# Inputs laid out by partition on the host, and adjacency tiles ahead of the node rows

### Which function is being tuned?

```python
def _L0_gnn_ref(adjacency, features, W, attn):      # N 2048, features 256
    h = features @ W
    s1 = h @ attn[:256, 0]
    s2 = h @ attn[256:, 0]
    e = jax.nn.leaky_relu(s1[:, None] + s2[None, :], negative_slope=0.2)
    e = jnp.where(adjacency > 0, e, NEG_BIG)
    return jax.nn.elu(jax.nn.softmax(e, axis=1) @ h)

def _L1_gnn_ref(h_source, h_target, edge_mask, ...):  # 8 heads of 32
    hs, ht = layer_norm(h_source, ...), layer_norm(h_target, ...)   # then masked by node
    q, k, v = ht @ Wq + bq, hs @ Wk + bk, hs @ Wv + bv              # split in heads, q / sqrt(32)
    logits = jnp.where(edge_mask[None] != 0, jnp.einsum('thd,shd->hts', q, k), NEG)
    ctx = jnp.einsum('hts,shd->thd', jax.nn.softmax(logits, axis=-1), v).reshape(T, D)
    ht = layer_norm(ht + mask(ctx @ Wo + bo), ln2_scale, ln2_bias)
    return ht + jax.nn.gelu(ht @ W1) @ W2

h = jnp.maximum(_layernorm(x), 0.0)
x = x + _L0_gnn_ref(adj, h, L0_gnn_W, L0_gnn_attn)
h = jnp.maximum(_layernorm(x), 0.0)
x = x + _L1_gnn_ref(h, L1_gnn_h_target, adj, nodemask, nodemask, ...)
```

### Which lines change?

The host gives x, the weights and the target rows with the partition as the first axis, so that a partition's data is one contiguous piece. Small inputs are stacked: the two first layer norm rows, three column vectors, the key and value weights, and four late rows. The value bias row is one of the late rows, and its reader waits for them. The strips of single values go. Three adjacency tiles are issued ahead of the wait for the projections, where there were two, and the node rows behind it. A spacer in on-chip memory shrinks by 256 columns.

```diff
-PAST_EARLY = 362
+PAST_EARLY = 106
-        ln1s, ln1b, bvr = (sb(n, [P, D]) for n in ("ln1s", "ln1b", "bvr"))
-        ln1s_col, ln1b_col, bq_col = (sb(n, [P, KC]) for n in ("ln1s_col", "ln1b_col", "bq_col"))
+        affine_rows, affine_cols = sb("affine_rows", [P, 2, D]), sb("affine_cols", [P, 3, KC])
-        ln2s, ln2b, bor = (sb(n, [P, D]) for n in ("ln2s", "ln2b", "bor"))
+        last_rows = sb("last_rows", [P, 4, D])
+        ln2s, ln2b, bor, bvr = (last_rows[:, i, :] for i in range(4))
-        LATE = 4 * 16
+        LATE = 2 * 16
...
-                sp.dma_start(x_tile[:, t % X_SLOTS, :], x[t * P:(t + 1) * P, :]).then_inc(x_loaded[t % X_SLOTS], 16)
+                sp.dma_start(x_tile[:, t % X_SLOTS, :], x[:, t, :]).then_inc(x_loaded[t % X_SLOTS], 16)
...
-                sp.dma_start(x_in_rows[:, first:end, :], x[first * P:end * P, :].rearrange("(t p) d -> p t d", p=P)).then_inc(x_in[g], 16)
+                sp.dma_start(x_in_rows[:, first:end, :], x[:, first:end, :]).then_inc(x_in[g], 16)
...
-            load_weight(w0, W0, w0_in)
-            for i in range(2):
-                sp.dma_start(att[:, i, :], attn0[i * D:(i + 1) * D, :].rearrange("d o -> o d").broadcast_to([P, D])).then_inc(w0_in, 16)
+            sp.dma_start(w0[:, :, 0:D], W0).then_inc(w0_in, 16)
+            sp.dma_start(att[:].rearrange("p i d -> p (i d)"), attn0.rearrange("n o -> o n").broadcast_to([P, 2 * D])).then_inc(w0_in, 16)
             for g in range(2, len(X_GROUPS)):
                 load_group(g)
-            sp.dma_start(node_rows_i[0:33, :], nodemask.rearrange("(a n) -> a n", a=1).broadcast_to([33, N])).then_inc(node_rows_in, 16)
-            sp.dma_start(target_rows[:], h_target.rearrange("(t p) d -> p t d", p=P)).then_inc(target_in, 16)
-            load_row(ln1s, ln1_scale, target_in)
-            load_row(ln1b, ln1_bias, target_in)
-            load_col(node_i, nodemask, node_in)
-            load_col(ln1s_col, ln1_scale, key_value_in)
-            load_col(ln1b_col, ln1_bias, key_value_in)
-            load_weight(wk, Wk, key_value_in)
-            load_weight(wv, Wv, key_value_in)
+            sp.dma_start(target_rows[:], h_target).then_inc(target_in, 16)
+            sp.dma_start(affine_rows[:], ln1_rows.broadcast_to([P, 2, D])).then_inc(target_in, 16)
+            sp.dma_start(key_value[:], Wkv).then_inc(key_value_in, 16)
+            sp.dma_start(affine_cols[:], ln1_cols).then_inc(key_value_in, 16)
             load_adj(0)
-            load_col(bq_col, bq, query_in)
-            load_weight(wq, Wq, query_in)
-            load_row(bvr, bv, query_in)
+            sp.dma_start(node_i[:], node_cols).then_inc(node_in, 16)
+            sp.dma_start(wq[:], Wq).then_inc(query_in, 16)
             load_adj(1)
+            load_adj(2)
             for t in range(X_SLOTS):
                 load_x(t)
             sp.wait_ge(A_proj, PAIRS)
-            load_row(bkr, bk, bias_in)
-            load_adj(2)
+            sp.dma_start(bkr[:], bk.rearrange("(a d) -> a d", a=1).broadcast_to([P, D])).then_inc(bias_in, 16)
+            sp.dma_start(node_rows_i[0:33, :], nodemask.rearrange("(a n) -> a n", a=1).broadcast_to([33, N])).then_inc(node_rows_in, 16)
             for t in range(3, NT):
                 load_adj(t)
...
                 if t == 6:
                     sp.wait_ge(bias_made, BIASED)
-                    sp.dma_start(wo[:], Wo.rearrange("(c p) n -> p c n", p=P)).then_inc(late_in, 16)
-                    for dst, v in ((ln2s, ln2_scale), (ln2b, ln2_bias), (bor, bo)):
-                        sp.dma_start(dst[:], v.rearrange("(a d) -> a d", a=1).broadcast_to([P, D])).then_inc(late_in, 16)
+                    sp.dma_start(wo[:], Wo).then_inc(late_in, 16)
+                    sp.dma_start(last_rows[:], late_rows.broadcast_to([P, 4, D])).then_inc(late_in, 16)
...
-            sp.dma_start(w1[:], W1.rearrange("(c p) n -> p c n", p=P)).then_inc(ffn_in, 16)
-            sp.dma_start(w2[:], W2.rearrange("(c p) n -> p c n", p=P)).then_inc(ffn_in, 16)
+            sp.dma_start(w1[:], W1).then_inc(ffn_in, 16)
+            sp.dma_start(w2[:], W2).then_inc(ffn_in, 16)
...
-            pool.wait_ge(query_in, 48)
+            pool.wait_ge(key_value_in, 32)
...
+                dve.wait_ge(late_in, LATE)
                 dve.wait_ge(C_unscaled, unscaled_before)
...
+    def by_partition(a):
+        return np.ascontiguousarray(a.reshape((-1, P) + a.shape[1:]).swapaxes(0, 1))
```

More of the change, by code:

```diff
@@ L78, with build @@
 EARLY_ROUNDS = 4
-def build(nc, x, adj, nodemask, W0, attn0, h_target, ln1_scale, ln1_bias, Wq, bq, Wk, bk, Wv, bv, Wo, bo,
-          ln2_scale, ln2_bias, W1, W2, out):
+def build(nc, x, adj, nodemask, node_cols, W0, attn0, h_target, ln1_rows, ln1_cols, Wkv, Wq, bk, Wo, late_rows, W1, W2, out):
     ctx = ExitStack()
@@ L101, in build @@
         minus_half = sb("minus_half", [P, NT])
-        ln1s, ln1b, bvr = (sb(n, [P, D]) for n in ("ln1s", "ln1b", "bvr"))
-        ln1s_col, ln1b_col, bq_col = (sb(n, [P, KC]) for n in ("ln1s_col", "ln1b_col", "bq_col"))
+        affine_rows, affine_cols = sb("affine_rows", [P, 2, D]), sb("affine_cols", [P, 3, KC])
+        ln1s, ln1b = (affine_rows[:, i, :] for i in range(2))
+        ln1s_col, ln1b_col, bq_col = (affine_cols[:, i, :] for i in range(3))
         node_i, node = sb("node_i", [P, NT], I32), sb("node", [P, NT])
@@ L137, in build @@
         node_rows_i = sb("node_rows_i", [P, N], I32, node_only)
-        wk, wv = (sb(n, [P, KC, D], scope=node_only) for n in ("wk", "wv"))
+        key_value = sb("key_value", [P, 2, KC, D], scope=node_only)
+        wk, wv = (key_value[:, i, :, :] for i in range(2))
         node_only.close()
@@ L294, in load_weight @@
-            def load_weight(dst, w, arrived):
-                sp.dma_start(dst[:, :, 0:D], w.rearrange("(c p) n -> p c n", p=P)).then_inc(arrived, 16)
+                sp.dma_start(x_tile[:, t % X_SLOTS, :], x[:, t, :]).then_inc(x_loaded[t % X_SLOTS], 16)
             def load_group(g):
                 first, end = X_GROUPS[g]
-                sp.dma_start(x_in_rows[:, first:end, :], x[first * P:end * P, :].rearrange("(t p) d -> p t d", p=P)).then_inc(x_in[g], 16)
+                sp.dma_start(x_in_rows[:, first:end, :], x[:, first:end, :]).then_inc(x_in[g], 16)
@@ L380, in queries @@
                     after(pool, Q_affine, n)
-                    pool.tensor_tensor(target_rows[:], target_rows[:], row[:].rearrange("p (o d) -> p o d", o=1).broadcast_to(wide), op).then_inc(Q_affine, 1)
+                    pool.tensor_tensor(target_rows[:], target_rows[:], row.rearrange("p (o d) -> p o d", o=1).broadcast_to(wide), op).then_inc(Q_affine, 1)
                 pool.wait_ge(Q_affine, 2)
@@ L403, in _ @@
             queries()
-            pool.wait_ge(query_in, 48)
-            pool.tensor_scalar(bq_col[:], bq_col[:], -QSCALE, None, ALU.mult).then_inc(bq_scaled, 1)
+            pool.wait_ge(key_value_in, 32)
+            pool.tensor_scalar(bq_col, bq_col, -QSCALE, None, ALU.mult).then_inc(bq_scaled, 1)
             pool.wait_ge(A_turned, PAIRS)
@@ L424, in stage_d_adds @@
                 pool.wait_ge(late_in, LATE)
-                pool.tensor_tensor(shift_masked[:], bor[:].rearrange("p (o d) -> p o d", o=1).broadcast_to(wide), own_node, ALU.mult).then_inc(D_base, 1)
+                pool.tensor_tensor(shift_masked[:], bor.rearrange("p (o d) -> p o d", o=1).broadcast_to(wide), own_node, ALU.mult).then_inc(D_base, 1)
                 pool.wait_ge(D_base, 1)
@@ L428, in stage_d_adds @@
                 pool.wait_ge(D_base, 2)
-                pool.tensor_tensor(shift_masked[:], ln2b[:].rearrange("p (o d) -> p o d", o=1).broadcast_to(wide), own_node, ALU.mult).then_inc(D_base, 1)
+                pool.tensor_tensor(shift_masked[:], ln2b.rearrange("p (o d) -> p o d", o=1).broadcast_to(wide), own_node, ALU.mult).then_inc(D_base, 1)
             def weight_parts(piece):
@@ L492, in turn_biases @@
             def turn_biases():
-                pe.wait_ge(key_value_in, 64)
+                pe.wait_ge(key_value_in, 32)
                 pe.wait_ge(A_hT, PAIRS)
@@ L511, in project_queries @@
                 pe.wait_ge(W_copied, 1)
-                pe.wait_ge(query_in, 48)
+                pe.wait_ge(query_in, 16)
                 for m in range(KC):
@@ L826, in high_key_value_weights @@
             def high_key_value_weights(c):
-                act.wait_ge(key_value_in, 64)
+                act.wait_ge(key_value_in, 32)
                 for w, high in ((wk, wk_a), (wv, wv_a)):
@@ L1020, in attention_weights @@
             def attention_weights():
-                dve.wait_ge(w0_in, 48)
+                dve.wait_ge(w0_in, 32)
                 for n in range(2 * KC):
@@ L1128, in target_stats @@
             def target_stats():
-                dve.wait_ge(target_in, 48)
+                dve.wait_ge(target_in, 32)
                 for t in range(TT):
@@ L1188, in sum_and_centre @@
```

(35 more changed lines are left out.)

### What did one profiled run look like?

One profiled execution on the slowest core, in us unless ns is written; L12 is line 12 of the kernel. 1 busy time (PEld: TensorE's weight loads), 2 busy tenths in 40 slices (PEclk: granted clock), 3 DMA queues, 4 the chain that ended last, 5 costly groups with the idle time before them and its releaser, 6 DMA issues.

```text
span 314.5 us, 6515 instructions; the slowest of 8 cores (305.4 to 314.5 us)
## 1 busy us (share of the span) xinstructions
PE 287.5 (91%) x2482; PEld 248.4 (79%) x2482; DVE 252.1 (80%) x554; ACT 204.0 (65%) x329; POOL 63.0 (20%) x88
## 2 busy tenths in 40 slices
PE   8799937978799999999999999989899999989886
PEld 6578727978799999999999999855566666667666
DVE  2596659799989999999999977787898888955442
ACT  3346693885387777887777984113687878689432
POOL 8124200090000000000000000050089900002020
PEclk9899995999799999999999999999999999999999
DMA  6937896305543233443413000000700000000000
GB/s 125 257 56 224 242 342 202 146 0 192 194 152 134 94 93 134 150 146 140 133 47 142 2 0 2 1 0 2 265 4 3 3 2 0 2 3 2 0 2 33
DMA packets 14506, 28.88 MB, mean 92 GB/s; under 512 B 3819, under 2 KB 11883, under 8 KB 12139
## 3 DMA queue, kind: packets, MB, share of 16 engines
q1 hardware_dynamic: 14476, 28.47, 28.9%
HBM read 28.20 MB, written 0.26 MB: 91 GB/s over the span
## 4 chain that ended last, share of the span: by engine, by line
PE 74%; DVE 11%; issue 6%; ACT 5%; DMA 2%; SPq 1%; POOL 0%; DVEq 0%; ACTq 0%
PE pa L544 27%; PE pt L457 9%; PE pq L457 7%; PE pq L633 6%; PE pq L480 5%; PE pa L648 4%; PE pt L580 4%; PE pt L591 3%; DMA att<-in_L_gnn_attn 2%; DVE ring L1154 2%; PE pa L762 2%; PE pq L742 2%; DVE edge L1052 1%; PE pa L614 1%; ACT edge L878 1%
## 5 line engine op out<-in xcount | busy, mean ns | idle before, releaser
L544 PE MATMUL pa<-proj_a,weight_a 128*128 128x256 f32 x256 | 76.6, 299 | 10.5 <-issue 7.5
L544 PE MATMUL pa<-proj_a,weight_b 128*128 128x256 f32 x256 | 74.0, 289 | 0.0
L544 PE MATMUL pa<-proj_b,weight_a 128*128 128x256 f32 x256 | 74.0, 289 | 0.0
L544 PEld LDWEIGHTS pa<-proj_a,weight_a 128*128 128x128 f32 x256 | 50.5, 197 | 13.2 <-issue 11.0
L544 PEld LDWEIGHTS pa<-proj_a,weight_b 128*128 128x128 f32 x256 | 50.7, 198 | 0.0
L544 PEld LDWEIGHTS pa<-proj_b,weight_a 128*128 128x128 f32 x256 | 50.7, 198 | 0.0
L869 ACT CAST weight_a<-pq 128x1024 fp32r<-128x1024 f32 x32 | 32.6, 1017 | 25.4 <-PE pq L457 24.5
L943 ACT ACTIVATE ring<-ring,least 128x1024 f32<-128x1024 f32 x32 | 37.0, 1157 | 8.9 <-DVE least L1154 8.9
L1061 DVE TENSOR_TENSOR weight_b<-pq,weight_a 128x1024 fp32r<-128x1024 f32 x32 | 39.1, 1223 | 2.3 <-ACT weight_a L869 1.9
L416 POOL TENSOR_TENSOR brstd<-own_var,minus_half 128x1 f32<-128x1 f32 x16 | 8.8, 552 | 148.8 <-DVE own_var L1092 148.8
L1154 DVE CUSTOM_DVE_ANT_0 ring<-pq,mask,least 128x512 f32<-128x512 f32 x48 | 34.0, 746 | 4.6 <-PE pq L633 4.6
(11 more groups left out here) (169 smaller groups left out, 523.5 us busy)
## 6 DMA issues: line engine op xcount, KB each, us to landing
adj_in<-in_adj SPq DMA_DIRECT2D x18, 1024.0 KB, 5.3
x_tile<-in_x SPq DMA_DIRECT2D x16, 128.0 KB, 2.7
w<-in_L_gnn_W SPq DMA_DIRECT2D x2, 1024.0 KB, 6.4
x_in_rows<-in_x SPq DMA_DIRECT2D x3, 512.0 KB, 11.3
x_in_rows<-in_x SPq DMA_DIRECT2D x2, 256.0 KB, 3.2
node_rows_i<-in_nodemask SPq DMA_DIRECT2D x1, 264.0 KB
w<-in_L_gnn_W SPq DMA_DIRECT2D x1, 256.0 KB, 4.7
att<-in_L_gnn_attn SPq DMA_DIRECT2D x2, 128.0 KB, 7.0
```

The source lines that it names most:

```text
L544: last = pe.matmul(pa[:, t % 2, 0:D], weights[:, h, k * P:(k + 1) * P], rows[:, j, :], start=(j == 0 and i == 0), stop=(j == NT - 1 and i ...
```

### How fast was the old version?

| what | value |
| --- | --- |
| time, median of 3 runs (lowest, highest) | 316.45 us (314.99, 316.84) |
| the profiled execution's own time | 316.35 us |
| its span (first to last instruction), slowest core, core 7 | 314.5 us |
| spans of the 8 cores | 305.4 to 314.5 us |
| mean granted TensorE clock of the cores | 0.978 to 0.994 |
| busy share of the span, core 7: TensorE, VectorE, ScalarE, GpSimd | 91%, 80%, 65%, 20% |
| DMA packets, all; under 512 B; under 2 KB | 14506; 3819; 11883 |
| bytes moved | 28.88 MB |
| chain that ended last, by engine | TensorE 74%, VectorE 11%, ScalarE 5%, DMA 2% |

### What did the forecast say?

At the kernel's head the bound was which transfer lands when, not TensorE or bandwidth. Savings of 1.5 + 2.9 + 0.9 + 0.5 = 5.8 us, less 0.5, gave 5.3, so 311.1 us, range 306.5 to 315.5 us.

### Faster or slower?

Run time went down by 1.0%.

| what | before | after |
| --- | --- | --- |
| median time, 20 runs of each | 316.4 us | 310.81 us |
| lowest and highest | 311.43, 335.18 us | 309.11, 313.5 us |
| ratio after to before | | 0.9896, 95% interval 0.9869 to 0.9923 |
| the profiled execution's own time | 316.35 us | 311.0 us |
| its span, slowest core | 314.5 us (core 7) | 309.2 us (core 5) |

The kernel is faster by 1.04% (0.77% to 1.31%). The ratio leaves out slow executions, those over 1.5% above the fastest of their kernel, which by the times are 11 of the 20 of the kernel before (above 316.1 us) and none of after; that is why the two medians lie 5.6 us apart and the ratio says 3.3 us (310.81 / 0.9896 = 314.1, less 310.81).

What follows compares the result with a forecast made beforehand.

Steps and rivals of the forecast that it cites:

- The waits of 2.87 and 1.91 us on adjacency tiles: Masks of tiles 1 and 2, before the first aggregation matmul: 2.87 us saved whole, half of 1.91 us, 0.9, saved.
- the 4.48 us that VectorE waits for the attention rows: Kernel head, VectorE idle until the attention rows land at 10.57 us: 1.5 us of it to be saved.
- Clock given back behind the first aggregation matmul: From 49 to 58 us: shorter TensorE idle returns 0.5 us of the roughly 2 us half speed costs.
- node rows behind the barrier and a change of the slowest core: Deduction of 0.5 us from the gain, for node rows loading behind the projections' barrier and another core becoming slowest.
- The rival: Adjacency contends with projection weights: no gain before 49 us, new idle, 319 to 320 us; chance of slower 0.05.
- new half-speed stretch: In the slower case, a new idle costs one more stretch at half speed, 2 to 4 us.

### Why was the prediction right, and where it was not?

The forecast was 311.1 us, from 316.45 us less 5.3 us. The time came out at 310.81 us. The main cause of the gain is the one named: before, adjacency tiles 1 and 2 landed after VectorE wanted to mask them, and the first aggregation matmul stood behind the second of those masks. From the end of the projections to that matmul the slowest core took 15.54 us before and 11.96 us after; over the 8 cores the mean went from 13.09 to 11.96 us, and after it is 11.96 us on every one. The spans of the eight cores fell by 2.1 us in the mean (309.3 to 307.2), and this stretch is the largest part of it, 1.1 us; 0.6 us lie ahead of it and 0.4 us behind. Tried one at a time, the parts of the change show what removes the wait. With only the column loads laid out by the host the stretch took at most 11.98 us, the time ratio was 0.9943, and the slowest core took 309.2 us in the mean, as with the whole change (309.4; the kernel before 311.7). With only the new layout of x and weights it took at most 12.22 us. With only the third tile issued early it still took up to 16.19 us in one profile and 13.31 us in another.

The steps, one by one, on the slowest cores of the two profiles:

- The waits of 2.87 and 1.91 us on adjacency tiles were counted as 2.9 (the whole) and 0.9 (half), together 3.8 us. Measured: 3.58 us. The sum was right, the split was not. On each core whose masks waited 1.1 us or more behind the end of the projections, the stretch grew by the sum of those waits less 1.0 to 1.2 us: by 3.58 for 4.78 us on core 7 before; by 1.14 for a single wait of 2.22 us on core 2 before, which so did not count whole; and with only the third tile early by 1.35 for 2.43 us and by 4.23 for 5.32 us. What comes off is slack ahead of the low weights: without a late tile VectorE waits there 0.89 us for ScalarE's weight_a. It comes off once, whichever mask waited.
- Of the 4.48 us that VectorE waits for the attention rows, 1.5 us were to be saved. This step failed. The rows landed at 10.31 us instead of 10.57, and the means over the cores were 9.76 and 9.89 us. Packets of 2 KB in place of 1 KB brought the first megabyte in hardly sooner. And the next x group landed at 13.04 us, later than the 12.74 us at which it was first used before. The projections ended 0.68 us earlier on this pair of cores, and with them goes a change of the clock that was not in the sum: from 12 to 20 us it was 0.79 on the core before and 1.00 on the core after.
- Clock given back behind the first aggregation matmul was put at 0.5 us, out of roughly 2 us that half speed was said to cost from 49 to 58 us. That cost was nearer 2.6 us: 54 matmuls passed there, where after, at full clock, 76 do. The rest of the kernel behind the first aggregation matmul took 264.3 us after 265.3, so 1.0 us on this pair; the means over the cores are 263.3 and 263.7 us. The sign was right, and on this pair the size was twice the forecast.
- 0.5 us was set aside for node rows behind the barrier and a change of the slowest core. The node rows cost nothing: they are used at 68.3 to 70.9 us, and no engine waits for them.

The sum of what was measured is 0.68 + 3.58 + 1.0 = 5.3 us, the difference of the two spans. That it meets the forecast of 5.3 us is in part luck, as 0.8 us too much at the head and 0.2 us too much for the waits were offset by 0.5 us too little for the clock and a cost of 0.5 us that did not come.

A larger error does not show in the time. The forecast gain was read from the worst core of one execution, while three of the eight cores of that execution had no tile late enough to delay anything and nothing to gain in that stretch: it was 11.96 or 11.97 us already. The time is set by the slowest of 8 cores, and after the change another core with another delay is that one. So the comparison gives 3.3 us (ratio 0.9896), not 5.3. The profile before was also of a long execution: in 38 others of that kernel the slowest core took 312.8 us in the mean (309.4 to 315.4 us) and reached the profiled 314.5 us in 10, while it took 309.4 us in the mean of the 20 after. The forecast chance of 0.68 for faster by over 1% goes with a gain of 5.3 us; measured was 1.04%, with an interval that reaches down to 0.77%. The start of the sum, 316.45 us, was the median of three runs and lay about 2.3 us above the 314.1 us that the ratio implies, which made up for it.

The rival, that 3 MB of adjacency ahead of the barrier would hold back what the projections need, did not come true as a cost. One x group is waited for 0.90 us (0.34 us before), with the first adjacency tile already issued; but the projections ended at 32.0 us in the mean of the cores after and at 32.6 us before, and no new half-speed stretch came: from 12 to 20 us all eight cores after show a clock of 1.00, where three of the eight before show 0.79, 0.79 and 0.92.

As to why the tiles were late: the node column was loaded as 2048 values of four bytes. Its own issue took 0.69 us on core 7, and the load behind it then 7.79 us (5.9 to 7.8 us on the eight cores), in which nothing else could go out. TensorE's work went on, but behind the hold the DMA engines ran short of it: on that core they moved only 75 GB/s from 20 to 26 us. The Trainium skill, in "DMA: Bandwidth & Descriptors", section "Anatomy of one DMA — SWDGE (gpsimd) path", says of loads that GpSimd issues that many descriptors can be emitted before the added cost shows. All loads of this kernel go out on SyncE's queue, so no run here tests that; on SyncE's queue the cost was there, and it stood at the next load. The same page, section "Specifications", gives 512 bytes as the least transfer for full rate. The runs fit with that: with the columns and the third tile changed, raising packets of 1 KB to 2 KB and more on top brought nothing that could be measured (ratio 0.9887 with the old packets, 0.9896 with the new ones).

The hold needs company to delay a mask. With the new layout and the third tile early, a hold of 6.75 to 10.04 us cost nothing at the masks: fewer loads stand ahead of the tiles. With the old layout and the hold, tile 1 was late though it stood ahead of the barrier. So the hold and the many loads of the old layout make the tiles late together, and taking away either was enough for the stretch to the first aggregation matmul (at most 11.98 and 12.22 us); the place behind the barrier adds to it for tile 2, and taking that away alone was not enough. Whether it is the size of the packets or the smaller number of loads that helps in the new layout was not taken apart.

Left open: the projections end at 30.2 to 35.9 us, over all cores and kernels, and this now spreads the cores more than anything else. On each of the ten cores where they ended after 33.6 us the clock from 12 to 20 us had fallen, to 0.57 to 0.92; on all but one of the others it was 1.00. In the profiles of the three kernels with two or all parts, the latest end was 33.0 us, in the others 34.1 to 35.9 us. With one profile of most kernels that is a hint that the parts together also help at the head, and no more; a run that isolates it was not made, and with the columns alone the slowest core took no longer in the mean (309.2 us) than with everything (309.4 us). Nor do the ratios rank the parts, as their intervals overlap.

### What carries over to other kernels?

Look at every core of a multi-core profile before forecasting from one: split each span at two or three landmarks, and the piece that differs between cores of the same program is what a change of transfers can win, while cores that already lack the delay bound the gain. On a queue that issues in order, a transfer of thousands of single values is paid by what is issued next; give such arrays from the host in the layout of the tile. And where a transfer is late, ask what is ahead of it in the queue as well as which barrier it stands behind: here shortening what was ahead was enough, and moving the third tile ahead of its barrier alone was not.

### What did the runs show of the hardware?

The cost of half clock depends on where it falls. In the kernel after, the windows of core 6 in 44 to 49, 61 to 67 and 75 to 81 us. The columns are the stretch and its length; busy us and count of TensorE's matmuls, its weight loads, VectorE, ScalarE and GpSimd; the granted clock as a share of full speed; the DMA engines' busy share; GB/s:

```profile
44.00:49.00 5.00, 4.43 (x38) 4.23 (x37) 4.93 (x7) 4.54 (x7) 0.00 (x0) 1.00 0.48 165
61.00:67.00 6.00, 4.53 (x36) 4.35 (x37) 5.79 (x13) 3.12 (x5) 2.56 (x5) 1.00 0.44 132
75.00:81.00 6.00, 6.00 (x53) 6.00 (x52) 5.89 (x10) 2.76 (x4) 0.74 (x2) 1.00 0.24 71
```

Core 4, the second of them:

```profile
61.00:67.00 6.00, 5.39 (x33) 5.42 (x34) 5.79 (x13) 1.75 (x2) 2.37 (x5) 0.72 0.54 145
```

Core 5, the first and the third:

```profile
44.00:49.00 5.00, 4.06 (x21) 4.09 (x22) 4.97 (x7) 5.00 (x6) 0.00 (x0) 0.66 0.79 221
...
75.00:81.00 6.00, 5.45 (x33) 5.48 (x34) 5.79 (x14) 1.46 (x2) 0.74 (x2) 0.72 0.42 166
```

Core 6 had full clock (2.4 GHz) in all three and needed 262.1 us from its first aggregation matmul to its end. Core 4 ran part of 61 to 67 us at 1.2 GHz, a mean of 0.72, and needed 262.1 us all the same: VectorE is busy 5.79 of 6 us there and sets the pace. Core 5 was down to 0.66 and 0.72 in the two others, where TensorE is the limit or becomes it, and needed 264.3 us. The shortest rest lies between 261.9 and 262.1 us in the kernel before, the kernel after and all experiments; so the 2 to 3 us between the cores of one program behind the first aggregation matmul go with the granted clock and not with the change. In after, the mean clock from that matmul to 100 us was 0.97 to 1.00 on the three cores that needed 262.1 or 262.2 us, 0.94 on the one that needed 262.7, and 0.91 to 0.94 on the four that needed 264.2 to 264.4; behind 100 us it was 1.00 on all.

Also not expected: the eight cores run the same program on the same amount of data, and the attention rows, 256 KB behind 768 KB of other loads, were first used up to 4.3 us apart within one execution, each time by a VectorE that had been waiting for them (7.99 us on core 6 and 12.26 us on core 7, with only the column loads changed).
